# Transformer layer on eight cores: the first norm's transposed copies on VectorE through four PSUM banks, weight conversion moved to heads 8 to 15, and x transposed kept by token tile

## The edit

Three things are done. In the first stage `ptp` becomes four banks (the two score banks and two of the z banks); VectorE alone copies all four groups, and the transposes of a group wait only for the copy of the same group of the tile before. ScalarE's copies are gone. `xnT` is kept as [token tile][chunk][token] instead of [four tiles][chunk][token of four tiles], so the copies and the loads and saves of a tile are contiguous, and the moving operand of q and k projections is read in four pieces of 128 columns, 2048 elements apart. The 32 conversions go from heads 0 to 10 (spans 2, 6, 10) to heads 8 to 14 (spans 2, 9, 16, 23, 30), and the steps of the second sequence's preparation come four spans later relative to its load.

```diff
@@ -172,11 +172,11 @@
 
 
 NX_LOAD = {15 * _j: _j for _j in range(NT)}
-NX_STAT = {15 * _j + 6 + _k: (_j, _k) for _j in range(NT) for _k in range(4)}
-NX_RSTD = {15 * _j + 11: _j for _j in range(NT)}
-NX_NORM = {15 * _j + 12 + _k: (_j, _k) for _j in range(NT) for _k in range(4)}
-NX_TURN = {15 * _j + 17: _j for _j in range(NT)}
-NX_SAVE = {15 * _j + 22: _j for _j in range(NT)}
+NX_STAT = {15 * _j + 10 + _k: (_j, _k) for _j in range(NT) for _k in range(4)}
+NX_RSTD = {15 * _j + 15: _j for _j in range(NT)}
+NX_NORM = {15 * _j + 16 + _k: (_j, _k) for _j in range(NT) for _k in range(4)}
+NX_TURN = {15 * _j + 21: _j for _j in range(NT)}
+NX_SAVE = {15 * _j + 26: _j for _j in range(NT)}
 assert max(NX_SAVE) < SPAN0[8]
 
 Z_DONE = {}
@@ -193,7 +193,7 @@
 class Sems:
     NAMES = ("pp_mm", "pp_ev", "sc_mm", "clip", "mask", "exp", "av_mm",
              "rcp", "zn", "zx0", "zx1", "zx2", "ones", "bn", "st", "lnv", "rs", "neg", "nmr", "ap",
-             "tp_mm", "tpv", "tpa",
+             "tp_mm", "tp_cp",
              "xq0", "xq1", "xt0", "xt1", "xs0", "xs1", "xr0", "xr1", "xr2", "xr3",
              "mt0", "mt1", "xa_mm", "gate", "gexp", "wx", "wt_mm", "wt_cp", "cst", "cstb", "cstm", "lagfb",
              "xl0", "xl1", "xl2", "xl3", "xc0", "xc1", "xc2", "xc3", "x2s0", "x2s1",
@@ -292,8 +292,8 @@
         for n in ("pp", "ps"):
             B[n] = [es.enter_context(nc.psum_tensor(f"{n}{i}", [P, 512], F32)) for i in range(2)]
         B["pz"] = [es.enter_context(nc.psum_tensor(f"pz{i}", [P, 512], F32)) for i in range(4)]
-        B["ptp"] = [t.bitcast(BF16) for t in B["ps"]]
         B["pzt"] = [t.bitcast(BF16) for t in B["pz"]]
+        B["ptp"] = [t.bitcast(BF16) for t in B["ps"]] + B["pzt"][0:2]
         nc.const_aps.register(F32, 1e-5, B["cst"][:, CST_EPS:CST_EPS + 1])
         nc.const_aps.register(F32, -0.5, B["cst"][:, CST_MHALF:CST_MHALF + 1])
         with nc.Block() as blk:
@@ -365,10 +365,8 @@
             if s == 0 and t in NX_SAVE:
                 j = NX_SAVE[t]
                 e.wait_ge(S[f"xt{j % 2}"], 16 * (j // 2 + 1))
-                e.dma_start(D_["xr"].ap()[j // 4].rearrange("p (c t) -> p c t", t=512)
-                            [:, :, j % 4 * 128:(j % 4 + 1) * 128],
-                            B[f"nt{j % 2}"][:, :].rearrange("p (c t) -> p c t", t=128)
-                            ).then_inc(S[f"xs{j % 2}"], 16)
+                e.dma_start(D_["xr"].ap()[j // 4][:, j % 4 * D:(j % 4 + 1) * D],
+                            B[f"nt{j % 2}"][:, :]).then_inc(S[f"xs{j % 2}"], 16)
             if t == SPAN0[NH - 1]:
                 for b in range(4):
                     load_residual(s, b)
@@ -396,10 +394,9 @@
         e.wait_ge(S[f"os{b}"], 16 * 16)
 
 
-def transposed_out(t, i, c0=0, n=NDC):
-
-    return bass.AP(t, (i // 4) * NDC * 512 + c0 * 512 + (i % 4) * 128,
-                   [[4 * NDC * 512, P], [512, n], [1, 128]])
+def transposed_out(t, i):
+
+    return bass.AP(t, (i // 4) * NDC * 512 + (i % 4) * 128, [[4 * NDC * 512, P], [512, NDC], [1, 128]])
 
 
 def c_chunk(B, c):
@@ -499,8 +496,8 @@
                                 [[1, 128]], ALU.is_ge, fill, base=0,
                                 channel_multiplier=-1).then_inc(S["mask"], 1)
 
-            if s == 0 and k % 4 == 2 and k < 12 and 3 * h + k // 4 < 32:
-                n = 3 * h + k // 4
+            if s == 0 and h >= 8 and k % 7 == 2 and k < 35 and 5 * (h - 8) + k // 7 < 32:
+                n = 5 * (h - 8) + k // 7
                 w, q, part = ("wo", "wf")[n // 16], n // 4 % 4, n % 4
                 e.dma_start(D_[w + "b"].ap()[q][:, part * 2048:(part + 1) * 2048],
                             D_[w].ap()[q][:, part * 2048:(part + 1) * 2048]).then_inc(S[w + "b"], 16)
@@ -576,16 +573,10 @@
 
 def scalar_program(e, B, D_, S):
     e.wait_ge(S["cst"], 32)
-    for i in range(NT + 2):
-        if i < NT:
-            if i >= 4:
-                e.wait_ge(S["tp_mm"], 4 * (i - 3))
-            norm(e, ln_first(0, i), B[f"xb{i % 4}"], B[f"xn{i % 4}"], B, S)
-        if i >= 2:
-            for g in (1, 3):
-                e.wait_ge(S["tp_mm"], 4 * (i - 2) + g + 1)
-                e.activation(transposed_out(B["xnT"], i - 2, 4 * g, 4), B["ptp"][1][:, 0:512],
-                             AF.Copy).then_inc(S["tpa"], 1)
+    for i in range(NT):
+        if i >= 4:
+            e.wait_ge(S["tp_mm"], 4 * (i - 3))
+        norm(e, ln_first(0, i), B[f"xb{i % 4}"], B[f"xn{i % 4}"], B, S)
     for s in range(NSEQ):
         for sp, (h, k, c, q0, q1) in enumerate(ALL):
             e.wait_ge(S["clip"], NSP * s + sp + 1)
@@ -777,10 +768,10 @@
     for i in range(NT + 1):
         if i + 2 < NT:
             first_stats(i + 2)
-        for g in (0, 2) if i < NT else ():
+        for g in range(4 if i < NT else 0):
             e.wait_ge(S["tp_mm"], 4 * i + g + 1)
-            e.tensor_copy(transposed_out(B["xnT"], i, 4 * g, 4),
-                          B["ptp"][0][:, 0:512]).then_inc(S["tpv"], 1)
+            e.tensor_copy(B["xnT"][:, i * D + g * 512:i * D + (g + 1) * 512],
+                          B["ptp"][g][:, 0:512]).then_inc(S["tp_cp"], 1)
         for _ in range((3 if i % 4 == 0 else 1) if i else 0):
             evict(e, 0, -1, n, B, S)
             n += 1
@@ -921,8 +912,7 @@
         pp = B["pp"][g % 2]
         if dc == 0:
             if h < 0 and kind == "v" and s == 0:
-                e.wait_ge(S["tpv"], 2 * y + 2)
-                e.wait_ge(S["tpa"], 2 * y + 2)
+                e.wait_ge(S["tp_cp"], 4 * y + 4)
             if h < 0 and kind == "v" and s and y % 4 == 0:
                 e.wait_ge(S[f"xr{y // 4}"], 64)
             if waited[kind] != (s, x):
@@ -931,13 +921,12 @@
             if g >= 2:
                 e.wait_ge(S["pp_ev"], g - 1)
         if kind == "v":
-            o = (y // 4) * NDC * 512 + dc * 512 + (y % 4) * 128
+            o = y * D + dc * 128
             r = e.matmul(pp[:, 0:256], B["xnT"][:, o:o + 128],
                          B["wv"][:, dc * 256:(dc + 1) * 256], start=(dc == 0), stop=(dc == NDC - 1))
         else:
-            o = y * NDC * 512 + dc * 512
-            r = e.matmul(pp[:, :], B["w" + kind][:, dc * DH:(dc + 1) * DH],
-                         B["xnT"][:, o:o + 512], start=(dc == 0), stop=(dc == NDC - 1))
+            tokens = bass.AP(B["xnT"], 4 * y * D + dc * 128, [[4 * NDC * 512, P], [D, 4], [1, 128]])
+            r = e.matmul(pp[:, :], B["w" + kind][:, dc * DH:(dc + 1) * DH], tokens, start=(dc == 0), stop=(dc == NDC - 1))
         if dc == NDC - 1:
             r.then_inc(S["pp_mm"], 1)
 
@@ -947,10 +936,10 @@
         for g in range(4 if i < NT else 0):
             if g == 0:
                 e.wait_ge(S["ap"], i + 1)
-            if 4 * i + g >= 2:
-                e.wait_ge(S[("tpv", "tpa")[g % 2]], 2 * i + g // 2)
+            if i >= 1:
+                e.wait_ge(S["tp_cp"], 4 * (i - 1) + g + 1)
             for j in range(4 * g, 4 * g + 4):
-                x = e.transpose(B["ptp"][g % 2][:, j % 4 * 128:(j % 4 + 1) * 128],
+                x = e.transpose(B["ptp"][g][:, j % 4 * 128:(j % 4 + 1) * 128],
                                 B[f"xn{i % 4}"][:, j * 128:(j + 1) * 128], B["idb"][:, :])
             x.then_inc(S["tp_mm"], 1)
         if i >= 1:
```

## The computation

```python
x = x + attention(layernorm(x))      # q, k, v projections; causal softmax with a linear bias per head; Wo
x = x + ffn(layernorm(x))            # x @ W.T + b + rank-16 update of the two best of 8 experts
```

```python
scores = einsum('bqhd,bkhd->bhqk', q, k) / sqrt(DH)
scores = clip(scores, -1024, 1024) + alibi_causal_mask
z      = einsum('bhqk,bkhd->bqhd', softmax(scores), v)
out    = einsum('bqhd,ohd->bqo', z, Wo)
```

## Baseline

| | before |
|---|---|
| time, median of 3 | 3045.48 us (3035.55 to 3054.84) |
| profiled execution | 3034.48 us, span 3032.9 us on core 7 |
| spans of the eight cores | 2992.8 to 3032.9 us |
| busy on core 7 | TensorE 93%, VectorE 50%, ScalarE 35%, GpSimd 8% |
| DMA packets under 512 B | 213216 of 295936 |
| granted TensorE clock, share of full speed, by core | 0.967 to 0.972 |

### Its profile

The page is one execution under the profiler, slowest core; times in us unless marked ns, Lnnn a source line. Parts: engine busy times, 40 slices in busy tenths (PEclk is TensorE's granted clock), DMA queues, the critical chain, the costliest instruction groups (busy, mean ns, idle before and its releaser), DMA issues.

```text
span 3032.9 us, 57202 instructions; the slowest of 8 cores (2992.8 to 3032.9 us)
## 1 busy us (share of the span) xinstructions
PE 2824.4 (93%) x18148; PEld 1604.4 (53%) x18148; DVE 1522.1 (50%) x3528; ACT 1047.5 (35%) x2161; POOL 257.4 (8%) x721
## 2 busy tenths in 40 slices
PE   3569988899999989999999999999999989999999
PEld 2345655566666544444445656666666644444443
DVE  3336555676666674442112456666666665443111
ACT  3326554554444442110000455444444453111000
POOL 0001111111101110000000111110010020000000
PEclk8679999999999999999999999999999999999999
DMA  6237998796322248767561223222222155777443
GB/s 182 70 56 126 139 129 119 154 111 90 67 38 38 53 128 213 203 174 229 178 181 48 52 40 53 39 38 40 38 37 40 24 150 133 203 195 216 132 125 108
DMA packets 295936, 332.64 MB, mean 110 GB/s; under 512 B 213216, under 2 KB 213344, under 8 KB 285408
## 3 DMA queue, kind: packets, MB, share of 16 engines
q1 hardware_dynamic: 244256, 151.15, 24.6%
q0 software_dynamic: 28352, 110.71, 19.4%
q10 hardware_dynamic: 23040, 67.12, 5.8%
HBM read 280.22 MB, written 92.27 MB: 123 GB/s over the span
## 4 chain that ended last, share of the span: by engine, by line
PE 81%; DMA 8%; DVE 4%; issue 3%; SPq 2%; ACT 1%; POOL 0%; DVEq 0%; ACTq 0%; POOLq 0%
PE pp L939 26%; PE pp L877 14%; PE pp L935 14%; PE pp L859 12%; PE pz L995 6%; PE ps L1008 6%; DMA nt0t<-na0t 4%; PE pp L885 1%; PE pp L880 1%; SPq L325 1%; DMA zTt<-xm0t 1%; PE pz L900 1%; DMA xb3t<-x 1%; DMA wvt<-wv 1%; DVE bs0t L623 1%
## 5 line engine op out<-in xcount | busy, mean ns | idle before, releaser
L935 PE MATMUL pp<-wvt,xnTt 128*128 128x256 bf16 x4096 | 531.3, 280 | 16.8 <-DMA wvt<-wv 9.5
L939 PE MATMUL pp<-xnTt,wqt 128*128 128x512 bf16 x2048 | 521.8, 382 | 6.9 <-DMA wqt<-wq 6.9
L939 PE MATMUL pp<-xnTt,wkt 128*128 128x512 bf16 x2048 | 517.9, 380 | 0.3 <-issue 0.3
L859 PE MATMUL pp<-wot,zTt 128*128 128x512 bf16 x2048 | 461.6, 381 | 7.5 <-DVE x2r1t L661 4.5
L877 PE MATMUL pp<-wft,zTt 128*128 128x512 bf16 x2048 | 465.9, 381 | 0.0
L935 PEld LDWEIGHTS pp<-wvt,xnTt 128*128 128x128 bf16 x4096 | 408.6, 101 | 93.8 <-issue 19.2
L859 PEld LDWEIGHTS pp<-wot,zTt 128*128 128x128 bf16 x2048 | 198.4, 98 | 235.0 <-issue 13.8
L877 PEld LDWEIGHTS pp<-wft,zTt 128*128 128x128 bf16 x2048 | 200.9, 98 | 228.5 <-issue 3.9
L939 PEld LDWEIGHTS pp<-xnTt,wqt 128*128 128x128 bf16 x2048 | 200.1, 98 | 191.0 <-issue 12.4
L939 PEld LDWEIGHTS pp<-xnTt,wkt 128*128 128x128 bf16 x2048 | 198.8, 98 | 184.9 <-issue 1.9
L819 DVE TENSOR_SCALAR sp1t<-ps 128x512 f32<-128x512 f32 (+3 forms) x384 | 220.5, 574 | 108.4 <-PE ps L1008 92.6
(11 more groups left out here) (179 smaller groups left out, 2901.3 us busy)
## 6 DMA issues: line engine op xcount, KB each, us to landing
wvt<-wv POOLq DMA_DIRECT2D x16, 1024.0 KB, 10.1
wqt<-wq POOLq DMA_DIRECT2D x32, 512.0 KB, 5.2
wkt<-wk POOLq DMA_DIRECT2D x32, 512.0 KB, 6.0
wot<-wobd POOLq DMA_DIRECT2D x32, 512.0 KB, 6.4
x2d<-x2r0t ACTq DMA_DIRECT2D x16, 1024.0 KB, 5.7
x2d<-x2r1t ACTq DMA_DIRECT2D x16, 1024.0 KB, 7.2
wft<-wfbd POOLq DMA_DIRECT2D x32, 512.0 KB, 8.2
xq0t<-x SPq DMA_DIRECT2D x8, 1024.0 KB, 6.4
```

Source lines behind the costliest of these rows:

```text
L859: r = e.matmul(B["pp"][g % 2][:, :], B["zT"][:, z:z + 128], B["wo"][:, og * 8192 + dc * 512:og * 8192 + (dc + 1) * 512], start=(dc == 0), ...
L935: r = e.matmul(pp[:, 0:256], B["xnT"][:, o:o + 128], B["wv"][:, dc * 256:(dc + 1) * 256], start=(dc == 0), stop=(dc == NDC - 1))
L939: r = e.matmul(pp[:, :], B["w" + kind][:, dc * DH:(dc + 1) * DH], B["xnT"][:, o:o + 512], start=(dc == 0), stop=(dc == NDC - 1))
```

## Forecast, written ahead of the run

The prediction took the kernel as bound by TensorE except in two places, the first stage and the early heads. It summed 3045.5 - 60 - 40 + 3 to about 2948 us, 8 in 10 between 2915 and 2985.

## Timing with the edit

The edit saved 4.3% of the run time.

| | before | changed |
|---|---|---|
| time, median | 3046.65 us (3035.55 to 3054.84) | 2914.85 us (2910.53 to 2919.13) |
| ratio | | 0.957, 95% interval 0.9528 to 0.9612 |
| profiled execution | 3034.48 us, span 3032.9 us (core 7) | 2914.85 us, span 2913.3 us (core 2) |
| spans of the eight cores | 2992.8 to 3032.9 us | 2876.8 to 2913.3 us |
| granted TensorE clock, by core | 0.967 to 0.972 | 0.985 to 0.991 |

The kernel is 132 us faster. The median on record for the changed kernel, 2916.99 us, is of four executions, one of which, at 3141.40 us, ran at a lower clock on one die; all other times in this document leave such executions out, and of a profile taken in one only the other die's cores are read.

What follows compares the result with a forecast made beforehand.

Steps and rivals of the forecast that it cites:

- the first stage: First stage: with four banks a tile takes 5 to 5.5 us instead of 11.2, for some 12 tiles; gain 60 us.
- both mechanisms: First stage: transposes no longer wait for copies of the same tile; early heads: waits for the second sequence's loads go.
- TensorE needs about as much at the low clock: First stage: TensorE's work for a tile takes about as long as VectorE's 5.0 us.
- The sum itself: First stage: 5 to 5.5 us instead of 11.2 for some 12 tiles makes 65 us less, before 5 off.
- The count of some 12 tiles: First stage: some 12 tiles would each take 5 to 5.5 us instead of 11.2.
- the 5 us taken off for late loads: Start of the first stage: x loads that come late take 5 us off the 65 us gain.
- The early heads: Early heads: waits for the second sequence's tiles go, 36 us, and some 4 more for lost clock; gain 40 us.
- How the load came late: Early heads: load issued late, SyncE standing behind a transpose of 35.6 us while the DMA engines were full.
- The charge for heads 8 to 15: Heads 8 to 15: moved conversions meet nearly idle DMA engines; 3 us charged for later weight loads.
- the second term: Early heads: the 40 us gain from waits for the second sequence's tiles and lost clock going away.
- The way to the other side: 4096 q and k matmuls: four-piece operand reads might cost 0.03 us each, 123 us back, ending near 3071 us.

## Afterwards

### Why the prediction was right, and where its terms were off

The prediction was 2948 us, between 2915 and 2985, faster with a chance of 0.93. The kernel took 2914.85 us (2916.99 by the median on record), against 3046.65 before. The direction and both mechanisms held, but the gain was 132 us and not 97, and the time lies on the very edge of the range.

**The main cause is the first stage.** It became 89 us shorter (first reload of `wq` at 170.7 us instead of 260.0), three quarters of the 119.6 us that the profiled span lost. Four tiles take 22.9 us instead of 51.5. The prediction said that with two PSUM banks the transposes of a tile waited for copies of the same tile, which stood behind other work, and that with four only VectorE's own work for a tile would be left. That is what the runs show. With four banks but ScalarE still copying two groups, the stage ended 67 us earlier than before; with VectorE copying all through two banks (and plain DMAs later in the kernel) it ended 48 us later than with four. Moving the copies off ScalarE is worth 22 us with four banks, where ScalarE's copies stand behind its norm of a later tile; the whole kernel took 2932.49 us without that move and 2914.85 with it.

**That term was mis-sized: 60 us where 89 came.**
- A tile was put at 5 to 5.5 us. It takes 4.4 in a row of plain tiles and 4.0 on the average of four ((22.9 - 6.9) / 4, where 6.9 is q and k). The prediction added up the single times of VectorE's instructions, but these overlap: four statistics took 2.39 to 2.47 us and not 2.72, four copies 1.35 (from 60.36 to 61.71 us) and not 1.60, and the statistics of every fourth tile run beside the q and k projections.
- "TensorE needs about as much at the low clock" did not come true, because the low clock itself went away. From 50 to 100 us the granted clock was 0.67 before, with TensorE idle nearly half of the time, and 1.00 in the changed kernel; 16 matmuls of the v projection took 1.79 us instead of 3.43, which is 2.4 GHz instead of 1.2. With VectorE alone on two banks or ScalarE sharing four it was still 0.75 and 0.83. The Trainium skill, "TensorE: Matmul & The Clock Gate", section "HAM oscillation — how this bites in real kernels", tells of bursts of matmuls between waits that each begin at the low clock. The trace before agrees: right behind a wait the 16 matmuls of v took 3.43 us for 4096 columns, and the 32 of q and k that follow them without a gap 6.92 us for 16384 columns, twice the rate.
- The sum itself was written too low. Twelve tiles at 5.7 to 6.2 us less each are 68 to 74 us, not 65.
- The count of some 12 tiles was about right, and so were the 5 us taken off for late loads. The 8 tiles in the middle gained 28.6 us for each four, which is 7.15 a tile. The first four, with the start, gained 25, since loads of x are on their chain (18.8 us in the changed kernel, up to 38.8 us). The last four gained 9: by the program VectorE has no statistics left ahead of the last copies, and the 14th tile came 5.7 us after the 13th already before the change. That is 91 us in all, of which 2 are lost again before the reload of `wq`.

**The early heads were right in kind.** The prediction was that VectorE's 39.4 us of waits for the second sequence's tiles, and TensorE's 36.0 behind them, would go and give 40 us. The waits are gone on all cores. The stretch from the first reload of `wq` to the end of the first attention fell by 35 us on the mean of the cores, by 17.6 on the quickest core and by 58.9 on the slowest (883.3 to 824.4). TensorE's recorded waits hold only a part of this loss: the granted clock was 0.88 from 500 to 600 us before and 1.00 now.

**How the load came late is as predicted, with one more link.** In the trace before, SyncE stood 18.3 us until a transpose of 35.6 us had landed, since the save of its result came next in the queue. After that, issuing the next transposing DMA held the queue for 13.0 us, where 1.2 is usual, and only then was the load issued.

**That moving the conversions did this is not shown as such.** The prediction gave the credit to three things at once: 24 conversions less in these heads, contiguous saves, four more spans. With every transposing DMA replaced by a plain one, moving the conversions alone took all of these waits away. So did the added spans with the contiguous saves, but for 2.9 us, when the conversions were put back. Each is about enough there. But there the loss was only some 12 us at the most to begin with (836.5 against 824.4), and in the real kernel it was up to 59. Which part frees SyncE's queue with the transposing DMAs in place stays open.

**The charge for heads 8 to 15 was not needed, and a cost came elsewhere.** The prediction charged 3 us for weight loads made late by the conversions. TensorE waits 4.5 us for `wq` in all, against 6.9 before. After the first attention the cores took 6.2 us more on the mean, 1900.0 against 1893.8. The slowest core took 28.6 more, 1918.2 against 1889.6, but that compares two different cores. Its TensorE waited 32.4 us for transposing DMAs of the second norm's output, against 8.4 on the slowest core before; over all cores these waits were 8.3 to 26.2 us before and 3.6 to 32.4 now, in sum 95 and 115. The eight cores now end the first attention within 3.5 us of each other, before within 44.4. Being in step does not cost time by itself: with plain DMAs and the whole change, six cores ended it within 3.7 us and took 1873 to 1891 us from there, as without the change (1873 to 1894, where the ends were 27 us apart). Whether it does with transposing DMAs is not tested.

**That the time still fell near the range is in part luck.** On the slowest core the terms were 60, 40 and -3 us of gain, and 89.3, 58.9 and -28.6 came. The last one, which nobody forecast, took back more than half of what the first two had brought beyond the prediction. On the mean of the cores it was 89, 35 and -6, so the second term was well sized and the miss is in the first.

**The way to the other side did not open.** The prediction feared that reading the moving operand of q and k in four pieces of 128 columns would cost 0.03 us a matmul. It costs nothing: 380 and 379 ns a matmul after, 382 and 380 before, and 32 of them take 6.92 us in both kernels.

### What to carry to other kernels

Where transposes go through PSUM in groups, count the banks against the groups of one tile. Here, with fewer banks than groups, the last groups waited for copies that stood behind other work of the copying engine, and the busy shares (TensorE 26.55 of 50 us, VectorE 15.04) showed no engine to blame. When waits between short bursts of matmuls go, add the clock that comes back, by rows at both levels, to the waits themselves. Sum the work of the engine that is left from start times in a row, not from the times of single instructions, which overlap. When several parts of a change relieve the same wait, each may be enough alone; do not split the gain among them by argument. And compare stretches on the mean of the cores as well as on the slowest: which core is slowest changes with the kernel.

### What the runs showed of the hardware that was not expected

- Issuing a transposing DMA of 128 KB held the issuing queue for 1.2 us at the median; before the change, under load, it was up to 14.6 us on core 7 and 19.1 on core 1, and what stood behind it in the same queue was issued that much later. A plain DMA of the same bytes held it for 0.465 us at the median, and up to 9.2 us on core 5. With plain DMAs the stretch of the heads took at most 13 us more than with the whole change, with transposing ones up to 59.
- A moving operand of four pieces of 128 columns, 4096 bytes apart, runs at the speed of a contiguous one, 379 ns for 512 columns.
- The clock can be won back along with the waits: 16 matmuls that took 3.43 us between waits took 1.79 once TensorE was busy 42 of 50 us instead of 27.
